# Two pieces of elementwise work moved from VectorE to GpSimd in a four-layer state-space kernel on eight cores

### What is the reference?

```python
hn = rmsnorm(residual, norm_w[i])
xi, z = split(hn @ ipw.T)
u = silu(causal_conv(xi, 4 taps) + cb)
dt_in, Bm, C = split(u @ xpw.T)
dt = softplus(dt_in @ dtw.T + dtb)
def step(h, inp):
    h = exp(dt_t[..., None] * A) * h + (dt_t * u_t)[..., None] * B_t[:, None, :]
    return (h, einsum('ben,bn->be', h, C_t))
y = (scan(step) + u * Dp) * silu(z)
h = y @ opw.T
```

### What does the change do?

GpSimd computes `dt u` of chunks 1 to 3 in all stages but stage 6, where VectorE keeps it. In every stage GpSimd subtracts the softplus correction of chunks 1 to 3 from `dt`, chunk by chunk; VectorE still computes the correction and adds the logarithm. The 78 identity transposes ahead of the first norm transposes are gone. Many places in the tables move by fractions of a step. Only the entries of the moved work are shown in full.

```diff
 VECTOR_AT = {
-    "full": {"convolve": 6.75, "rest0": 10.25, "rest1": 10.5, "sum0": 11.5, "sum1": 12.5, "dtu0": 12.5, "dtu1": 12.5,
-             "dtu2": 12.5, "dtu3": 12.5},
...
+    "full": {"convolve": 7, "rest0": 10.25, "lost0": 10.25, "lost1": 10.5, "sum0": 11.5, "sum1": 12.5, "dtu0": 12.5},
...
+POOL_AT = {
+    "full": {"rest1": 10.5, "dtu1": 12.5, "dtu2": 12.5, "dtu3": 12.5},
+    "states": {"rest1": 10.5},
+    "last": {"rest1": 13.25, "dtu1": 13.25, "dtu2": 15.5, "dtu3": 16},
+    "first": {"rest1": 16.5, "dtu1": 17, "dtu2": 17, "dtu3": 17.5}}
 WARM_AT = {
-    "full": {13.25: 6},
-    "last": {0.25: 4, 1: 2, 2.25: 3, 6.25: 8, 7: 2, 9.5: 6, 12: 4, 15.5: 3}}
-ROOT_BEHIND = {"full": 2, "states": 2, "last": 1}
+    "full": {3.5: 6, 4: 4, 12.5: 6, 12.75: 6},
+    "last": {0: 2, 0.75: 8, 2.25: 3, 4.75: 4, 7.75: 4, 9.25: 6, 9.5: 6, 11.5: 8, 11.75: 3, 12.5: 4}}
+ROOT_BEHIND = {"full": 2, "states": 2, "last": 3}
...
             pe.wait_ge(consts_made, 2)
-            keep_warm(78)
             norm_transposes(0)
...
             def make_dtu(v, c):
+                if v > 0 and c == 0:
+                    dve.wait_ge(dtu_made, EC * v)
...
+            def softplus_rest(v, cs):
+                h, n = v % 2, cs.stop - cs.start
+                pool.wait_ge(lost_made, EC * v + cs.stop)
+                for c in range(cs.start, cs.stop):
+                    pool.tensor_tensor(dt[h][:, c, :], dt[h][:, c, :], soft[:, c, :], ALU.subtract).then_inc(rest_made, 1)
+
+            def make_dtu(v, c):
+                pool.wait_ge(dtu_made, EC * v + c)
+                pool.wait_ge(dt_made, EC * (v + 1))
+                pool.wait_ge(u_made, EC * (v + 1))
+                pool.tensor_tensor(dtu[v % 2][:, c, :], dt[v % 2][:, c, :], uu[v % 2][:, c, :], ALU.mult).then_inc(dtu_made, 1)
...
             def stage(u):
                 for k in range(STEPS):
+                    around(u, k)
+                    around(u, k + 0.25)
                     if by_pool(k) and step(u, k) > 0:
...
+                    around(u, k + 0.5)
+                    around(u, k + 0.75)
```

More of the change, by code:

```diff
@@ L63 @@
 TENSOR_AT = {
[2 rows of a table removed]
[2 rows of a table added]
              "dtT1": 19.5, "dtT2": 22.5, "dtT3": 26.25},
[10 rows of a table removed]
[9 rows of a table added]
                       "out1": 18}}
 SCALAR_AT = {
[4 rows of a table removed]
[4 rows of a table added]
              "dtT3": 26.75},
[15 rows of a table removed]
-VECTOR_AT = {
-    "full": {"convolve": 6.75, "rest0": 10.25, "rest1": 10.5, "sum0": 11.5, "sum1": 12.5, "dtu0": 12.5, "dtu1": 12.5,
-             "dtu2": 12.5, "dtu3": 12.5},
[L102 to L109, removed]
[15 rows of a table added]
+VECTOR_AT = {
[4 rows of a table added]
+             "exact": 15.5},
+    "first": {"diagonals": 1.5, "lost1": 16.5, "sum1": 17},
+    "output": {"gate0": 12, "gate1": 12.5, "gate2": 15.5, "gate3": 17, "residual0": 18, "residual1": 18.5},
+    "output_last": {"gate0": 5.5, "gate1": 10.25, "gate2": 13.75},
+    "output_states": {"gate0": 11.25, "gate1": 13.25, "gate2": 15.5, "gate3": 17.5, "residual0": 18.25,
+                      "residual1": 19}}
+POOL_AT = {
[3 more added lines that the diff above has]
+    "first": {"rest1": 16.5, "dtu1": 17, "dtu2": 17, "dtu3": 17.5}}
 WARM_AT = {
-    "full": {13.25: 6},
-    "last": {0.25: 4, 1: 2, 2.25: 3, 6.25: 8, 7: 2, 9.5: 6, 12: 4, 15.5: 3}}
-ROOT_BEHIND = {"full": 2, "states": 2, "last": 1}
+    "full": {3.5: 6, 4: 4, 12.5: 6, 12.75: 6},
+    "last": {0: 2, 0.75: 8, 2.25: 3, 4.75: 4, 7.75: 4, 9.25: 6, 9.5: 6, 11.5: 8, 11.75: 3, 12.5: 4}}
+ROOT_BEHIND = {"full": 2, "states": 2, "last": 3}
 WARM_END = 116
@@ L1192, in convolve, with softplus_lost @@
                                              op0=ALU.mult, op1=ALU.add).then_inc(conv_done, 1)
-            def softplus_rest(v, cs):
+            def softplus_lost(v, cs):
                 h, n = v % 2, cs.stop - cs.start
@@ L1312, in around @@
                 for i, part in enumerate(SOFTPLUS_PARTS):
+                    for v in prepared(VECTOR_AT, f"lost{i}", u, at):
+                        softplus_lost(v, part)
                     for v in prepared(VECTOR_AT, f"rest{i}", u, at):
@@ L1345, in _ @@
             normalise_input(1)
+            softplus_lost(0, SOFTPLUS_PARTS[0])
             softplus_rest(0, SOFTPLUS_PARTS[0])
@@ L1390, in multiply, with softplus_rest, around @@
                 pool.tensor_tensor(buffer(u, k)[:], buffer(u, k)[:], c_all[g][:], ALU.mult).then_inc(made, 1)
+            def softplus_rest(v, cs):
+                h, n = v % 2, cs.stop - cs.start
+                pool.wait_ge(lost_made, EC * v + cs.stop)
[6 more added lines that the diff above has]
+                pool.tensor_tensor(dtu[v % 2][:, c, :], dt[v % 2][:, c, :], uu[v % 2][:, c, :], ALU.mult).then_inc(dtu_made, 1)
+            def around(u, at):
+                for v in prepared(POOL_AT, "rest1", u, at):
+                    softplus_rest(v, SOFTPLUS_PARTS[1])
+                for c in range(1, EC):
+                    for v in prepared(POOL_AT, f"dtu{c}", u, at):
+                        make_dtu(v, c)
             def root_mean_square(v):
```

### What did one profiled run look like?

How to read it: one execution, slowest core, us unless ns; L and a number is a source line. 1 busy time by engine, 2 the same in 40 slices (tenths; PEclk the granted TensorE clock), 3 DMA queues, 4 the chain that set the end, 5 groups by cost and what they waited for, 6 DMA issues and landing times. The chain is left out here.

```text
span 1150.4 us, 15230 instructions; the slowest of 8 cores (1130.3 to 1150.4 us)
## 1 busy us (share of the span) xinstructions
PE 992.0 (86%) x5678; PEld 785.1 (68%) x5678; DVE 933.2 (81%) x967; ACT 682.1 (59%) x1092; POOL 577.7 (50%) x184
## 2 busy tenths in 40 slices
PE   9889988987899888987899888995779778889997
PEld 5576667765786667756786577754765367779886
DVE  4699599996999799988999699978946299996414
ACT  5655754757554855666555755675489966431532
POOL 2166347744665466663666366663663037682000
PEclk9678779997999989998999889987887677899999
DMA  5800156104520176004600346003464291087000
GB/s 171 222 1 1 5 121 177 37 1 68 164 65 1 22 146 183 9 3 75 203 17 1 32 137 189 1 3 74 125 212 140 22 238 56 4 227 202 1 1 20
DMA packets 54603, 97.03 MB, mean 84 GB/s; under 512 B 34112, under 2 KB 40512, under 8 KB 46976
## 3 DMA queue, kind: packets, MB, share of 16 engines
q1 hardware_dynamic: 50864, 84.49, 29.4%
q0 software_dynamic: 3664, 11.53, 3.4%
HBM read 92.87 MB, written 3.26 MB: 84 GB/s over the span
## 5 line engine op out<-in xcount | busy, mean ns | idle before, releaser
L1376 POOL TENSOR_TENSOR hx<-dtu,b_all 128x2048 f32<-128x2048 f32 x63 | 286.7, 4552 | 382.3 <-DVE hx L1284 174.5
L733 PEld LDWEIGHTS bank<-diag_b,dtuT 128*128 128x128 f32 x2048 | 278.0, 216 | 79.6 <-issue 66.9
L733 PE MATMUL bank<-diag_b,dtuT 128*128 128x128 f32 x2048 | 289.3, 303 | 47.1 <-DVE hx L1252 42.6
L709 PE MATMUL bank<-ident,hx 128*128 128x128 f32 x1792 | 246.4, 298 | 30.3 <-DVE hx L1284 23.4
L1390 POOL TENSOR_TENSOR hx<-hx,c_all 128x2048 f32<-128x2048 f32 x57 | 259.2, 4547 | 22.6 <-DVE hx L1256 18.5
L709 PEld LDWEIGHTS bank<-ident,hx 128*128 128x128 f32 x1792 | 227.8, 155 | 53.2 <-DVE hx L1284 26.6
L1035 ACT ACTIVATE bank<-dt,aneg 128x512 f32<-128x512 f32 x224 | 151.9, 688 | 185.1 <-DVE hx L1256 184.8
L1252 DVE TENSOR_TENSOR_SCAN hx<-bank,hlast,hx 128x512 f32<-128x512 f32 x128 | 153.9, 1259 | 11.9 <-ACT bank L1035 11.9
L1256 DVE TENSOR_TENSOR_SCAN hx<-hx,hlast,bank 128x512 f32<-128x512 f32 x128 | 153.2, 1256 | 2.5 <-PE bank L733 2.5
L1035 ACT ACTIVATE hx<-dt,aneg 128x512 f32<-128x512 f32 x224 | 142.6, 709 | 0.0
L1284 DVE TENSOR_TENSOR hx<-hx,c_all 128x2048 f32<-128x2048 f32 x54 | 135.5, 2509 | 2.9
(11 more groups left out here) (145 smaller groups left out, 1212.9 us busy)
## 6 DMA issues: line engine op xcount, KB each, us to landing
c_all<-bc_rows SPq DMA_DIRECT2D x28, 1024.0 KB, 9.2
b_all<-bc_rows SPq DMA_DIRECT2D x16, 1024.0 KB, 12.7
diag_b<-diag_rows SPq DMA_DIRECT2D x14, 1024.0 KB, 8.5
c_all<-h_dram SPq DMA_DIRECT2D x8, 1024.0 KB, 7.0
h_True<-h_dram POOLq DMA_DIRECT2D x2, 4096.0 KB, 22.9
win<-w_in_dram SPq DMA_DIRECT2D x4, 1024.0 KB, 6.8
c_all<-w_dram SPq DMA_DIRECT2D x3, 1024.0 KB, 10.4
w_True<-w_dram POOLq DMA_DIRECT2D x3, 1024.0 KB, 12.8
```

The lines of the kernel that those rows point to most:

```text
L709: i = pe.matmul(ysum[c % 2][:, t * P:(t + 1) * P], buffer(u, k)[:, n, t * P:(t + 1) * P], ident[:], is_transpose=True, start=False, stop=( ...
L733: i = pe.matmul(slot[n][:, t * P:(t + 1) * P], dtuT[:, t, c * P:(c + 1) * P], diag_b[:, (PE_GROUPS.index(g) * GROUP + n) * NT + t, :], sta ...
L1376: pool.tensor_tensor(buffer(u, k)[:], dtu[u % 2][:, c:c + 1, :].to_broadcast([P, GROUP, TOK]), b_all[POOL_GROUPS.index(g)][:], ALU.mult).t ...
```

### How fast was the old version?

| | before |
|---|---|
| median of 3 runs | 1143.68 us (1143.07 to 1149.31) |
| profiled execution: its own time | 1152.21 us |
| profiled execution: span of the slowest core | 1150.4 us |
| TensorE busy | 992.0 us (86%) |
| VectorE busy | 933.2 us (81%) |
| ScalarE busy | 682.1 us (59%) |
| GpSimd busy | 577.7 us (50%) |

### Did it help?

The edit cost 2.2% of the run time.

The changed kernel takes 1167.26 us (median of 4 runs, 1163.16 to 1174.41) against 1144.69 us for the kernel before beside it: ratio 1.0215, 95% interval 1.0179 to 1.0251. It is about 22 us slower. In the two profiled executions every core after is slower than the slowest one before: spans of 1155.9 to 1162.2 us against 1130.3 to 1150.4 us, in the mean 1158.5 against 1142.1 us.

A forecast was written before the change was run, and what follows sets the result against it. VectorE was taken to bound most of the middle of a stage. 1143.7 - 17.6 + 3 gave about 1129 us, raised to 1131 for moved places that fit less well; 8 times in 10 between 1118 and 1145.

The forecast's parts named there:

- VectorE bounds the middle of a stage: Most of a stage's middle: VectorE busy 29.96 of 30 us, TensorE 28.31, GpSimd 22.84; once per stage VectorE falls to 21.88.
- The work to be taken from it: On VectorE, ahead of scans: `dt u` products of 15.3 us in seven stages and subtractions of 14.1 in eight, 29.4 us.
- a loss of 3 us: At the head, TensorE's clock starts lower without the transposes, taken to cost 3 us.
- GpSimd has room for that: At step 13 GpSimd idles 8.13 us behind VectorE's product with C; new pieces, 6.8 us a stage, fall there.
- A piece of 128x512 on GpSimd: Six such pieces a stage, each about 1.14 us, a quarter of the 4552 ns 128x2048 product.
- The 60% of the saved time: Of 29.4 us saved on VectorE, 17.6 us counted as won, limited by TensorE, waits in the dip and a longer softplus chain.
- The counter-case: VectorE's gain becomes waits for TensorE and late `dt u`, about 1.6 us in seven stages, plus 3 at the head: 1158 us.

### Why was the prediction wrong?

The prediction said 1131 us, faster, with a range from 1118 to 1145 us. The kernel took 1167.26 us, ratio 1.0215.

**The main cause of the outcome.** GpSimd's products and VectorE's instructions with two operands in SBUF exclude each other for the whole of an instruction. The move took 28.4 us from VectorE, and the instructions left on it were kept out for 30.3 us more: product with C, the two sums and the small product that saves a state are busy 204.0 us instead of 173.7, on the slowest core of each; on all eight cores it is 202.6 to 204.0 us instead of 168.6 to 173.7. With the two pieces of work put back on VectorE, and the new places and the new head kept, the kernel took 0.9971 of the time before; with the move alone, in the kernel with its old places and head, it took 1.0118. With GpSimd's new pieces only writing, and reading nothing, the product with C came down to 136.2 us from 145.8 (135.5 before the change).

**What was right.** VectorE bounds the middle of a stage: 29.97 of 30 us after the change as 29.96 before. The work to be taken from it was right too: 29.4 us forecast, 28.4 measured. At the head a loss of 3 us was forecast, as TensorE would start at a lower clock without the transposes; the first projection products took mostly 1.06 us each instead of 0.59, and the first scan started 2.0 us later in the mean over the cores (44.7 against 42.7 us). With the 78 transposes put back the kernel took 1.0173 of the time before, no clear gain.

**The step that failed.** "GpSimd has room for that": its idle time of 8.13 us at step 13 was counted as room into which the pieces fall while VectorE runs on, and the cost of the two engines to each other was put at nothing. The room wasn't free. GpSimd stood still there because its next product waited for VectorE's product with C, and in 6.5 of the 8.13 us VectorE ran two-operand instructions (289.81 to 296.35 in the trace before: the sum over three chunks, `dt u`, the product with C). Pieces put there meet them: three `dt u` pieces took 5.96 us, where three at the shortest length would be 3.8. And they pushed GpSimd's own 4.5 us products from their place. Before, those lay under VectorE's four scans, which they don't disturb, and ended as VectorE's next two-operand instruction began. The trace of the kernel before shows it, VectorE first, then GpSimd:

```profile
283.27 0.73 DVE L1206 SCALAR_TENSOR_TENSOR dt<-dtu,ln_one,dt 128x512 f32<-128x512 f32 x1
...
305.80 2.29 DVE L1284 TENSOR_TENSOR hx<-hx,c_all 128x2048 f32<-128x2048 f32 x1
```

```profile
278.82 4.52 POOL L1376 TENSOR_TENSOR hx<-dtu,b_all 128x2048 f32<-128x2048 f32 x1 [15.09 <-DVE hx L1284]
...
301.14 4.53 POOL L1390 TENSOR_TENSOR hx<-hx,c_all 128x2048 f32<-128x2048 f32 x1
```

GpSimd's products end there at 283.34 and 305.67, and VectorE's instructions start at 283.27 and 305.80. After, the products ran into them: the sum over chunk 0 took 3.98 us instead of 0.73 in stage 1, the product with C 4.33 instead of 2.29. In the stretch of 35 us from the correction on, against the kernel with the work put back, VectorE saved 3.57 us and lost 6.39 us, 5.30 of them kept out and 1.09 in a wait for ScalarE.

**A term mis-sized.** A piece of 128x512 on GpSimd was put at a quarter of the 128x2048 product, 1.14 us. The shortest took 1.258 us, and the means were 1.859 and 1.736 us, as they too are kept out by VectorE. The 60% of the saved time that was to come through, 17.6 us, had no measured counterpart: VectorE's busy time rose by 7.7 us.

**The counter-case.** The way named to a slower kernel was that VectorE's gain turns into waits for TensorE and for late `dt u`. TensorE isn't in it: VectorE waited 45.7 us for TensorE before and 46.8 us after, all its waits of that kind added up. Late results have a smaller share: VectorE waited 6.4 us for GpSimd's subtraction, in two places. ScalarE, which makes the decays in the same order, stood 34.6 us for VectorE's `dt u` before and 68.2 us for `dt u` of both engines after. The rows of the kernel after (who waited for whom: us in total, times, longest):

```profile
ACT uu L1006 <- DVE dtu L1241: 45.1, 9, 7.8
...
ACT uu L1006 <- POOL dtu L1414: 23.1, 17, 3.3
```

But VectorE didn't wait longer for ScalarE by it, 148.5 us in all against 153.2 before. The 1.09 us that the scans of step 14 waited for ScalarE in stage 1 fit such a delay, but no run isolates it.

**How it could have been read beforehand.** The profile before had the sign in it: the product with C took 2.51 us in the mean and 2.27 us at the shortest, up to 5.11 us, and its small 128x4 product, 0.22 us at the shortest, once took 3.40. The instructions of a group do the same work each time, so a spread like that asks for a cause outside the instruction. The Trainium skill, "GPSIMD Engine Reference", section "1. Specifications", has GpSimd's SBUF interfaces shared with VectorE, with contention against instructions that have two SBUF inputs. The runs agree, with the 30.3 us above.

**What stays open.** In the profiled executions the cores are 16.5 us slower in the mean: 2.0 us up to the first scan, 11.2 in stages 0 to 4, 1.3 in stages 5 to 7, and 2.0 behind the last scan. The last 2.0 us come with the new places: they are there with the work put back on VectorE (2.1) and with the transposes put back (2.2), and gone with the move alone (-0.1). The medians of the timed executions differ by 22 us; where these last 6 us come from stays open. The run in which GpSimd's pieces only write, and subtraction and `dt u` are left out, fell to 1.0089, yet with the sum over chunk 0 still kept out; a run with neither effect wasn't made.

### What carries over to other kernels?

Before moving elementwise work from VectorE to GpSimd, look at what VectorE does at that time: if it is an instruction with two operands in SBUF, the two ran one after the other here, and nothing was won. Room on GpSimd was time in which VectorE ran scans or read from PSUM. In a schedule where GpSimd's long products already lie under such work, inserted pieces can do harm by shifting them: with the subtraction moved by one product, the sum over chunk 0 was free again (8.7 us for eight instead of 21.6) and the sum over three chunks took 26.3 instead of 14.4. Compare the mean of a group with its shortest instruction: here the difference was time kept out (2698 against 750 ns for the sum over chunk 0), and it is booked as busy.

### What did the runs show of the hardware?

- The wait is for the whole of the other's instruction: VectorE's sum over chunk 0, 0.72 us of work, took 3.98 us and ended 0.55 us after GpSimd's product.
- A small instruction is hit as well: the 128x4 product with a scalar for each partition took 0.22 us at the shortest and up to 2.77 us in the kernel after (3.40 before), though it has only one tile operand. Each one that took over 0.4 us, 11 before and 13 after, began during a GpSimd product and ended 24 to 32 ns behind its end. It is of a form, `tensor_scalar`, that the Trainium skill, "SBUF — State Buffer", section "Who interferes with whom", counts as able to take both ports where its operands allow; the trace agrees by these ends.
- Scans with one operand in PSUM aren't hit: 1256 to 1260 ns in the mean before and after, with GpSimd's products beside them. Nor is VectorE's product of a PSUM bank with a tile in SBUF: 655 to 692 ns for all 28, before and after.
- GpSimd writing a constant isn't hit by VectorE's two-operand product and doesn't hit it: 0.53 us a piece, and 2.28 us for the product beside it.
- Without the 78 transposes, with 6.70 us of TensorE work in the first 20 us instead of 17.48, the granted clock of the next 20 us was higher, 0.88 to 0.95 over the cores instead of 0.71 to 0.87. But the first projection products of the slowest core, at 15 to 20 us, took mostly 1.06 us each instead of 0.59.
